# Set-up merged into layer 0, attention masks and cross transpositions in small tiles

**Profiler page.** The page is one execution under the profiler, slowest core; times in us unless marked ns, Lnnn a source line. Parts: engine busy times, 40 slices in busy tenths (PEclk is TensorE's granted clock), DMA queues, the critical chain, the costliest instruction groups (busy, mean ns, idle before and its releaser), DMA issues.

```text
span 2431.5 us, 62427 instructions
## 1 busy us (share of the span) xinstructions
PE 2269.9 (93%) x24066; PEld 1841.4 (76%) x24067; DVE 1401.2 (58%) x2837; ACT 1142.3 (47%) x2617; POOL 653.4 (27%) x833
## 2 busy tenths in 40 slices
PE   5969999979979997999999979998999989998998
PEld 3647888857659996788888859996888866667998
DVE  4756666647763333666666555545666655764333
ACT  3765445437653332444344335445455436664333
POOL 1552222226642221111111110002222215652222
PEclk9989999979989998999999989998999998999999
DMA  6620000020022113000000010000000002001111
GB/s 199 81 37 18 16 16 15 14 76 24 28 82 61 58 58 129 5 2 2 2 2 2 2 36 1 0 0 19 16 16 13 16 13 83 26 30 59 58 58 42
DMA packets 78750, 85.79 MB, mean 35 GB/s; under 512 B 19907, under 2 KB 69648, under 8 KB 78384
## 3 DMA queue, kind: packets, MB, share of 16 engines
q1 hardware_dynamic: 56016, 41.55, 7.3%
q10 hardware_dynamic: 14128, 19.74, 2.6%
q0 software_dynamic: 8368, 21.15, 2.4%
HBM read 52.35 MB, written 21.40 MB: 30 GB/s over the span
## 4 chain that ended last, share of the span: by engine, by line
PE 85%; DVE 4%; ACT 2%; issue 1%; ACTq 1%; POOL 0%; DMA 0%; POOLq 0%; DVEq 0%; SPq 0%
PE ps_all L2200 3%; PE ps_all L2202 3%; PE ps_all L2201 3%; PE ps_all L1431 3%; PE ps_all L1059 3%; PE ps_all L1457 3%; PE ps_all L1029 3%; PE ps_all L1832 3%; PE ps_all L1443 3%; PE ps_all L984 3%; PE ps_all L985 2%; PE ps_all L986 2%; PE ps_all L1043 2%; PE ps_all L2225 2%; PE ps_all L2227 2%; PE ps_all L2226 2%
## 5 line engine op out<-in xcount | busy, mean ns | idle before, releaser
L1224 POOL TENSOR_TENSOR s_kx<-s_qkt,const 128x512 f32<-128x512 f32 x128 | 131.6, 1049 | 448.0 <-ACT s_qkt L1154 448.0
L539 POOL TENSOR_TENSOR a_probs<-a_probs,a_sm 128x1024 f32<-128x1024 f32 x32 | 60.9, 1904 | 385.0 <-DVE a_sm L534 385.0
L1580 POOL TENSOR_TENSOR c_kx<-c_qkt,const 128x512 f32<-128x512 f32 x128 | 130.6, 1037 | 118.1 <-ACT c_qkt L1523 117.9
L2200 PE MATMUL ps_all<-f_wh,f_xh 128*128 x396 | 154.4, 390 | 5.3 <-DVE f_xl L2348 5.3
L1162 ACT ACTIVATE s_pt<-ps_all 128x512 f32<-128x512 f32 x128 | 69.6, 595 | 185.8 <-PE ps_all L1043 185.8
L2201 PE MATMUL ps_all<-f_wh,f_xl 128*128 x396 | 148.5, 375 | 0.0
L2202 PE MATMUL ps_all<-f_wl,f_xh 128*128 x396 | 148.5, 375 | 0.0
L1921 ACT ACTIVATE self_w<-ps_all,a_q_bias 128x256 f32<-128x256 f32 x128 | 53.8, 471 | 196.7 <-PE ps_all L1768 196.7
L2343 DVE SCALAR_TENSOR_TENSOR f_h<-ps_all,rstd,f_act_g 128x688 f32<-128x688 f32 x66 | 61.7, 935 | 142.0 <-PE ps_all L2202 128.9
L2225 PE MATMUL ps_all<-f_dh,f_hh 128*128 x396 | 116.9, 295 | 4.0 <-DVE f_hl L2358 4.0
L510 DVE TENSOR_REDUCE s_mx<-ps_all 128x8 f32<-128x512 f32 x128 | 82.5, 686 | 60.6 <-PE ps_all L1029 60.6
(11 more groups left out here) (319 smaller groups left out, 7423.6 us busy)
## 6 DMA issues: line engine op xcount, KB each, us to landing
s_v_swap<-s_v_own SPq DMA_DIRECT2D x128, 68.0 KB, 2.1
f_x_in<-x_sorted SPq DMA_DIRECT2D x66, 128.0 KB, 2.0
x_res<-x_sorted SPq DMA_DIRECT2D x66, 128.0 KB, 2.1
x_sorted<-x_res POOLq DMA_DIRECT2D x1, 4224.0 KB, 17.2
l_rows<-in_x SPq DMA_DIRECT2D x32, 128.0 KB
x_res<-in_x SPq DMA_DIRECT2D x32, 128.0 KB
x_res<-x_back SPq DMA_DIRECT2D x1, 3584.0 KB, 14.4
l_rows<-in_ctx SPq DMA_DIRECT2D x32, 64.0 KB
```

Of the source, the lines that this page charges most:

```text
L1224: ins = nc.gpsimd.tensor_tensor(kx[:, p % 2, c], qkt[:, p % 2, 2 + c].rearrange("p (b k) -> p b k", b=2).unsqueeze(2) .broadcast_to([P, 2, ...
L1580: ins = nc.gpsimd.tensor_tensor(kx[:, p % 2, b], qkt[:, p % 2, 1, b * S:b * S + S].unsqueeze(1).broadcast_to([P, RH, S]), const[:, C_H8X:C ...
L2200: nc.tensor.matmul(bank, x_high, wh[:, w_at], start=(c == 0), stop=False)
```

**Starting point.**

| what | value |
|---|---|
| median of the runs | 2440.89 us |
| the profiled execution's own time, its span | 2433.26 us, 2431.5 us |
| TensorE busy | 2269.9 us, 93% |
| VectorE, ScalarE, GpSimd busy | 1401.2, 1142.3, 653.4 us (58%, 47%, 27%) |
| chain that ended last | TensorE 85%, VectorE 4%, ScalarE 2% |
| 0 to 10 us: VectorE busy, share of DMA | 2.15 us, 0.77 |
| 10 to 20 us: VectorE busy, share of DMA | 3.09 us, 0.85 |
| 30 to 150 us (layer 0): TensorE busy | 119.60 of 120 us |

**Computes.**

```
# layer 0 (memory = context)
memory_proj = memory @ W_mem.T
attn = softmax(hidden @ memory_proj.T / sqrt(256))
gate = sigmoid(concat(hidden, attn @ memory_proj) @ W_gate.T + b_gate)
x = rmsnorm(hidden + gate * (attn @ memory_proj))
# layers 1 and 3
vm[:, :-1] = (token_type[:, :-1] == 1) & (token_type[:, 1:] == 1)
q, k, v = split(where(vm, x @ v_qkv, x @ l_qkv));  q, k = rotary(q, k, position_ids)
scores = where(lower_triangle, q @ k.T * scale, lowest);  p = softmax(scores)
cross: softmax(cq @ ck.T * scale) @ cv            # 16 heads of width 8, no mask
feed-forward: where(vm, ff_v(mi), ff_l(mi))       # tokens are sorted by vm first
# layer 2
sim = where(media_mask, q @ k.T, lowest);  softmax(sim) @ v
```

**Change tried.** The set-up block is gone; its buffers and operations move into layer 0's block. SyncE sends the first pair's rows ahead of the constants, and the inputs of the tables behind the second pair's; the next stage's weights leave from SyncE behind pair 5 and no longer from ScalarE's queue, which now loads layer 0's own. Four row buffers stand instead of three. VectorE makes the tables in pieces: `shapes` before pair 0, `tables`, `totals_copy` and `slots` in the steps of pairs 0, 1 and 2, the key mask in step 9; TensorE's small products for them stand between those of the pairs. GpSimd sends the fills of the two DRAM tables in step 3, and its scatters run twelve steps behind the loop instead of six. The masks of self attention and of layer 2's attention are written by four matmuls of 64x64 weights for each pair, instead of two of 128x128; cross attention turns its probabilities by sixteen transpositions of 64 rows, with a bank for each half of the rows, and `pt` gets a new order. The operations in `shapes`, `tables` and `slots` are those of the old set-up block.

```diff
         const = sb("const", [P, C_KEEP])
         ident_b = sb("ident_b", [P, P], BF16)
         causal_b = sb("causal_b", [P, S], BF16)
-        block_b = sb("block_b", [P, P], BF16)
+        pick_b = sb("pick_b", [P, 2, S], BF16)
...
+        const_in = count("const_in", 16)
         shapes_in = count("shapes_in", 16)
+        table_ok = count("table_ok")
+        table_pe = count("table_pe")
         keymask_in = count("keymask_in", 16)
         weights_in = [count(f"weights_in{u}", 16) for u in range(2)]
-        rows_in_sem = [count(f"rows_in{u}", 16) for u in range(3)]
+        rows_in_sem = [count(f"rows_in{u}", 16) for u in range(4)]
...
-        with ExitStack() as own:
-            route = sb("route", [P, C_ALL - C_KEEP], F32, own)
...
-                R, X, M, Z = 3, 3, 3, 3
+                R, X, M = 4, 3, 3
...
-                    for p in range(R):
+                    load(0)
+                    sp.dma_start(const[:], t["consts"][:, 0:C_KEEP]).then_inc(const_in.handle, 16)
+                    load(1)
+                    sp.dma_start(m_raw[:], t["mask_BxS_ik0"]).then_inc(shapes_in.handle, 16)
+                    sp.dma_start(pos_raw[:], t["pos_1xS"].broadcast_to([S, S])).then_inc(shapes_in.handle, 16)
+                    sp.dma_start(route[:], t["consts"][:, C_KEEP:C_ALL]).then_inc(shapes_in.handle, 16)
+                    for p in range(2, 6):
                         load(p)
+                    load_next(sp)
+                    load(6)
                     km = t["mask_BxS2_bk0"].rearrange("(n two) k -> two n k", two=2)
-                    for u in range(2):
-                        sp.dma_start(km_raw[S * u:S * u + S], km[u:u + 1].broadcast_to([S, PAIRS, S])) \
+                    for u in range(4):
+                        sp.dma_start(km_raw[S // 2 * u:S // 2 * u + S // 2],
+                                     km[u % 2:u % 2 + 1].broadcast_to([S // 2, PAIRS, S])) \
                             .then_inc(keymask_in.handle, 16)
-                    for p in range(R, PAIRS):
+                    for p in range(7, PAIRS):
                         load(p)
...
+                        else:
+                            pe.wait_ge(table_ok.handle, table_ok.at((13, 17)[p]))
...
+                    def shapes_t():
+
+                        pe.wait_ge(table_ok.handle, table_ok.at(10))
+                        nc.tensor.matmul(ps_o[:, 0:2 * HD], onehot[:].rearrange("p r s -> p (r s)"),
+                                         const[0:S, C_ROPE:C_ROPE + 2 * HD], start=True, stop=True)
+                        nc.tensor.transpose(ps_o[:, P:P + B], vm_bs[:].rearrange("p r s -> p (r s)"), ident[0:B, 0:B]) \
+                            .then_inc(table_pe.handle, 1)
+
+                    def totals():
+                        pe.wait_ge(table_ok.handle, table_ok.at(15))
+                        nc.tensor.matmul(out_banks[1][0:PAIRS, 0:P], vm_b[:, 0:PAIRS], ones_b[:], start=True, stop=True) \
+                            .then_inc(table_pe.handle, 1)
+
+                    def ranks():
+                        pe.wait_ge(table_ok.handle, table_ok.at(16))
+                        nc.tensor.matmul(out_banks[1][:, P:P + NT], upper_b[:], vm_b[:], start=True, stop=False)
+                        nc.tensor.matmul(out_banks[1][:, P:P + NT], totals_b[:], upper33_b[:], start=False, stop=True) \
+                            .then_inc(table_pe.handle, 1)
+
+                    pe.wait_ge(const_in.handle, const_in.at(1))
                     xt_(0)
...
+                    shapes_t()
                     for p in range(PAIRS + 1):
                         if has(p):
                             scores(p)
...
+                        if p == 0:
+                            totals()
+                        if p == 1:
+                            ranks()
 
...
                 def _(act):
                     previous_done(act)
-                    load_next(act)
+                    load_l0(act, loaded.handle)
...
+                    def shapes():
+
+                        dve.wait_ge(shapes_in.handle, shapes_in.at(3))
+                        dve.wait_ge(const_in.handle, const_in.at(1))
+                        nc.vector.tensor_scalar(m_one[:], m_raw[:], 1.0, None, ALU.is_equal).then_inc(table_ok.handle, 1)
+                        nc.vector.memset(vm_bs[:], 0.0).then_inc(table_ok.handle, 1)
...
+                    def tables():
+
+                        nc.vector.memset(stat[:], 1.0)
+                        dve.wait_ge(table_pe.handle, table_pe.at(1))
+                        nc.vector.tensor_copy(rope[:], ps_o[:, 0:2 * HD]).then_inc(table_ok.handle, 1)
+                        for u in range(2):
+                            nc.vector.tensor_copy(
+                                vm[S * u:S * u + S, :, 0],
+                                ps_o[S * u:S * u + S, P:P + B].rearrange("p (n two) -> p n two", two=2)[:, :, u]) \
+                                .then_inc(table_ok.handle, 1)
+                        dve.wait_ge(table_ok.handle, table_ok.at(13))
...
+                        nc.vector.tensor_copy(totals_b[:], out_banks[1][0:PAIRS, 0:P]).then_inc(table_ok.handle, 1)
+                        nc.vector.tensor_copy(ident_b[:], ident)
+                        nc.vector.tensor_copy(causal_b[:], const[:, C_CAUSAL:C_CAUSAL + S])
+
...
+                    def slots():
+
+                        dve.wait_ge(table_pe.handle, table_pe.at(3))
+                        nc.vector.tensor_copy(rank[:], out_banks[1][:, P:P + NT]).then_inc(table_ok.handle, 1)
+                        nc.vector.tensor_copy(token_i[:], routed(C_TOK, PAIRS))
...
+                        dve.wait_ge(table_ok.handle, table_ok.at(23))
+                        nc.vector.tensor_tensor(slot_i[:], slot_f[:], slot_l[:], ALU.add).then_inc(table_ok.handle, 1)
...
+                    def masks():
+
+                        for r in range(2):
+                            for b in range(2):
+                                at = S * r + S // 2 * b
+                                nc.vector.tensor_copy(pick_b[S * r:S * r + S, b],
+                                                      const[S * r:S * r + S, C_IDENT + at:C_IDENT + at + 1].broadcast_to([S, S]))
+                        dve.wait_ge(keymask_in.handle, keymask_in.at(4))
+                        nc.vector.tensor_scalar(keymask[:], km_raw[:], 1.0, -MASKED, ALU.subtract, ALU.mult)
+
+                    shapes()
                     memory_copy(0)
                     gate_x_bias(0)
                     for p in range(PAIRS + 4):
@@ -850,9 +846,14 @@
                             max_(p)
                         if has(p + 1):
                             memory_copy(p + 1)
+                        if p == 0:
+                            tables()
                         if p == 1:
-                            dve.wait_ge(keymask_in.handle, 32)
-                            nc.vector.tensor_scalar(keymask[:], km_raw[:], 1.0, -MASKED, ALU.subtract, ALU.mult)
+                            totals_copy()
+                        if p == 2:
+                            slots()
+                        if p == 9:
+                            masks()
                         if has(p - 2):
                             add_gated(p - 2)
                         if has(p):
@@ -865,6 +866,17 @@
...
+                    nc.gpsimd.memset(eps6[:], 1e-6)
+                    nc.gpsimd.memset(eps5[:], 1e-5)
+                    nc.gpsimd.memset(half_neg[:], -0.5)
+                    nc.gpsimd.memset(nowhere[:], NOWHERE)
+                    nc.gpsimd.memset(zeros, 0.0).then_inc(hpad_ok.handle, 1)
+
+                    def fill():
+                        pool.wait_ge(hpad_ok.handle, hpad_ok.at(1))
+                        pool.dma_start(home_d.rearrange("(n p) a -> n (p a)", p=P), nowhere[:]).then_inc(fill_ok.handle, 16)
+                        pool.dma_start(x_sorted.rearrange("(n p) d -> p n d", p=P),
+                                       zeros.unsqueeze(1).broadcast_to([P, NT, D])).then_inc(fill_ok.handle, 16)
...
                             pool.wait_ge(fill_ok.handle, fill_ok.at(2))
+                            pool.wait_ge(table_ok.handle, table_ok.at(24))
                         pool.indirect_dma_start(home_d, bass.IndirectOffsetOnAxis(slot_i[:, p:p + 1], 0),
                                                 token_i[:, p:p + 1], None).then_inc(home_put.handle, 16)
...
                     for p in range(PAIRS + 2):
                         if has(p):
                             keep_context(p)
+                        if p == 3:
+                            fill()
                         if has(p - 2):
                             rstd_(p - 2)
-                        if 6 <= p:
-                            put_home(p - 6)
-                    for p in range(PAIRS - 4, PAIRS):
+                        if 12 <= p:
+                            put_home(p - 12)
```

(167 more changed lines are left out.)

1 line of the change is left out of this document (removed).

**Outcome.** Faster: a run takes 1.7% less time than it did.

The changed kernel takes 2400.4 us (median of four runs, 2398.68 to 2403.09) against 2440.98 us: 40.6 us less, ratio 0.9831 with a 95% interval of 0.9806 to 0.9856. The forecast was 2392 us in a range of 2374 to 2416.

What follows compares the result with a forecast made beforehand. TensorE was taken to bound self, cross and latent stages, and only the order to bound the start. Terms -19.3 + 4 + 5.8 - 17 - 22 = -48.5 us took 2440.9 to about 2392 us, range 2374 to 2416.

Steps and rivals of the forecast that it cites:

- The cross transpositions: Cross attention: sixteen transpositions with half the moving columns replace eight taking 1.02 us; -0.35 us for 64 pairs, -22 us.
- The start: Before layer 0's first product: rows requested near 0.72 us, product at about 8.2 us instead of 27.43; -19.3 us.
- The tables in layer 0: Tables move into VectorE's stream between the first pairs; of 5.2 us busy time, 4 us charged to the path.
- The scatters: GpSimd after layer 0's loop: ten index scatters instead of four, 0.96 us each, ahead of self attention; +5.8 us.
- The masks: Self and latent attention: four overlapping mask tiles need some 0.25 us instead of 0.43; -0.18 us for 96 pairs, -17 us.
- The forecast's rival: Small tiles queue: masks cost 0.86 us, +41 us over 96 pairs, transpositions unchanged; about 2473 us; chance of slower 0.04.

**Why the prediction was right on the whole, and which steps were wrong.**

**The main cause.** The kernel got 40.6 us faster (2440.98 to 2400.4) because the masks of self and latent attention, written by four matmuls of 64x64 weights instead of two of 128x128, gave about 21.5 us, and the merged set-up, with its fourth row buffer, 13.0 us net; the cross transpositions gave only some 4 to 7 us. With the merge alone the kernel took 2426.28 us, where the old kernel on the same chip took 2439.27; with the masks as well, but the old transpositions, 2404.75.

**In part luck.** The forecast was a gain of 48.5 us, 8 more than measured. The cross transpositions alone fell short by 15 us; the masks gave 4.5 more than forecast, and a fourth row buffer, worth 4.6 us when tried alone, was not in the sum.

**The start (forecast -19.3 us, measured -17.2).** Right in mechanism: the rows went out at 0.73 us instead of 20.00. The 7.43 us from the rows' request to the first product, taken over from before, was too short: the constants were now asked for behind the first rows, the first transposition waited for them until 8.79 us, and the last weight held the product until 10.25. With the set-up block kept and its fills of DRAM tables sent later, that product came at 21.84 us instead of 27.43, so a third of the gain came from no longer waiting for 4.2 MB of zeros.

**The tables in layer 0 (forecast +4 us, measured +2.4).** From layer 0's first product to its last norm it took 135.7 us instead of 133.3. That all of this is the tables is not shown: the trace names one wait of TensorE for a table, 0.7 us, and the difference holds the fourth row buffer too, with which alone the old kernel took 132.7 us.

**The scatters (forecast +5.8 us, measured +7.6).** That six more scatters behind the loop would push self attention back was right; the price of one was read as its busy 0.96 us, while the chain has 0.30 us of issue between two, 1.26 us a scatter. Sending two in a step until they had caught up brought self attention's first transposition from 164.0 to 155.7 us and the time to 2392.53.

**The masks (forecast -17 us, measured about -21.5).** That small tiles overlap was right; the size came out near for other reasons than the forecast's. It argued from the scores' 0.25 ns a column that the mask would fall from 0.43 to 0.25 us, but at that rate the 2048 columns of four tiles are 0.52 us, more than before. The mask became 0.34 us, 0.17 ns a column: over 96 pairs some 9 us, half of the forecast. The larger part, some 13 us, is the scores behind it, which the forecast left as they were: they no longer follow a full-size matmul and fell from 1.04 to 0.92 us in self attention and from 1.09 to 0.93 in latent attention. It is the masks' doing: with the merge alone mask and scores took 0.43 and 1.04 us in self attention, with only the masks changed as well 0.34 and 0.92. The forecast's rival, small tiles queueing one behind the other at 0.86 us, did not occur. On the Trainium skill's page "TensorEngine Tiling (Array Packing)", section Tiling Modes, different tiles can load weights and multiply in parallel; the trace agrees, with four matmuls of 512 columns in 0.34 us where two full ones took 0.43.

**The step that failed: the cross transpositions (forecast -22 us, measured -7.1 in the stages).** The forecast took 0.35 us off their 1.02 us for each of 64 pairs. They did lose 0.38 us, but a pair went only from 5.25 to 5.12 us. Two things took the rest back. First, 0.19 us: the 1.02 us held a cost that belongs to the change from 64x64 tiles to full size, not to the transpositions. Eight of the same size took 0.87 us in self attention, where they follow full-size matmuls. With transpositions in small tiles the first full-size work is the query projection, and its four products went from 0.45 to 0.64 us; with the old transpositions put back they were at 0.45 again. The projection's first weight load now starts with its first matmul (both at 579.31 us), where before it started 0.11 us ahead (605.03 and 605.14), which fits a load that is no longer hidden. On the Trainium skill's page "TensorEngine Tiling (Array Packing)", Key Properties, a change of tiling mode drains TensorE; these rows agree in that the first full-size work pays, 0.15 to 0.19 us. Second, 0.07 us: both halves of the turned probabilities now become free only after all sixteen transpositions, so ScalarE's copies begin later, and the copy that frees the values' bank stood behind another. The value products took 1.11 us instead of 1.04; with that copy moved one place forward they took 1.04 again, and a pair 5.05 us.

**What the forecast did not name.** The fourth row buffer, a small line of the diff: alone in the kernel before it gave 4.6 us (2438.31 to 2433.70). With three, TensorE can wait for rows that land late. In the trace of the run with the fills sent later, also with three buffers, three requests of rows held SyncE's queue for 3.6 to 4.2 us each and TensorE waited for rows, 2.9 us at the longest; with four buffers alone two held it, for 3.55 and 4.15 us, and TensorE did not wait. In the profiled execution of before, 7.7 us under its median, no request of rows took over 1.9 us and TensorE waited 1.9 us for rows; so its page probably hid most of this, though no slower execution of that kernel was profiled. Why the requests take so long stays open. Of the difference between the medians (40.6 us) and the spans (32.8) some 3 to 5 us stay open.

**To carry to other kernels.**

Price a group of matmuls from a place where it follows work of the same tile shape, and count the changes of shape in the loop before and after: a change that only moves the switch to the next group wins less than its own rows say. Work moved behind a loop is paid at its period on the chain (1.26 us here), not at its busy time (0.96), when the next stage's work stands behind it on the same engine. When a profiled execution is well under the median of its runs, part of what a typical one spends may not be in its rows: here a fourth row buffer was worth 4.6 us, and the page had 1.9 us of waits for rows.

**What was not expected of the hardware.**

- Scatters of 128 single words, issued by GpSimd, came no closer than 1.26 us in these traces: 0.96 us each and 0.30 us of issue; two sent in one step of layer 0's loop were 1.35 us apart.
- The first full-size matmuls after 64x64 or 64x128 tiles cost 0.15 to 0.2 us more: eight transpositions 1.02 us against 0.87 behind full-size work, the four products of the query projection 0.64 against 0.45, self attention's first output product (512 columns) 0.43 against 0.23 for the next.
- A full-size mask ahead of small-tile scores made those 0.12 us longer in self attention (1.04 against 0.92 us).
- In six of the eight traces some request of a pair's rows by SyncE held its queue for 3.3 to 6.9 us, where most take 0.3 to 0.4; all of these came after the scatters had begun. That the scatters cause it is not shown: with two of them in a step no request took over 2.1 us.
